# A two-layer transformer on one core: the sixth rotation of the next head projected behind the values

### Which function is being tuned?

```python
x = x + _L1_attn_ref(_layernorm(x, axis=-1), L1_attn_Wq, L1_attn_Wk, L1_attn_Wv, L1_attn_Wo)

def _L1_attn_ref(hidden_states, Wq, Wk, Wv, Wo):
    q = (hidden_states @ Wq).reshape(b, t, NH, D).transpose(0, 2, 1, 3)
    k = (hidden_states @ Wk).reshape(b, t, NKV, D).transpose(0, 2, 1, 3)
    v = (hidden_states @ Wv).reshape(b, t, NKV, D).transpose(0, 2, 1, 3)
    ...
    q = q * cos + _rotate_half(q) * sin
    k = k * cos + _rotate_half(k) * sin
    k = jnp.repeat(k, groups, axis=1)
    v = jnp.repeat(v, groups, axis=1)
    attn = jnp.einsum('bhtd,bhsd->bhts', q, k) * scale
    attn = jnp.where(causal, -jnp.inf, attn)
    attn = jax.nn.softmax(attn, axis=-1)
    out = jnp.einsum('bhts,bhsd->bhtd', attn, v)
    out = out.transpose(0, 2, 1, 3).reshape(b, t, NH * D)
    return out @ Wo
```

### What was edited?

The list that orders the projections is changed: the last rotation, unit 4 (the second query head's earlier rows), stands behind the four value blocks. While a head's first sequence is attended to (not in the first head, which keeps `MIXED_ORDER`), it moves from the last slot of the second block to the last slot of the third, and the value blocks each move one slot ahead. While the second sequence is, it moves from the last slot of the sixth block to the last slot of the eighth. The first projection of a head waits for the bank of what now stands last, a rotation.

```diff
 FIRST_ROTATED = [0, 1, 3, 5, 2, 4]
-UNIT_ORDER = FIRST_ROTATED + list(range(NROT, NPROJ))
+UNIT_ORDER = FIRST_ROTATED[:-1] + list(range(NROT, NPROJ)) + FIRST_ROTATED[-1:]
 MIXED_ORDER = [u for pair in zip(FIRST_ROTATED, range(NROT, NPROJ)) for u in pair] + FIRST_ROTATED[NVAL:]
...
                 if before is None:
-                    pe.wait_ge(v_taken, from_one(copies(g - 1, 0, NPROJ - 1)))
+                    pe.wait_ge(swapped_ready, from_one(rotations(g - 1, 0, UNIT_ORDER[-1])))
```

### What did one profiled run look like?

How to read it: one execution, slowest core, us unless ns; L and a number is a source line. 1 busy time by engine, 2 the same in 40 slices (tenths; PEclk the granted TensorE clock), 3 DMA queues, 4 the chain that set the end, 5 groups by cost and what they waited for, 6 DMA issues and landing times.

```text
span 958.6 us, 17538 instructions
## 1 busy us (share of the span) xinstructions
PE 896.4 (94%) x6217; PEld 581.8 (61%) x6217; DVE 725.4 (76%) x1499; ACT 616.4 (64%) x1245; POOL 359.1 (37%) x404
## 2 busy tenths in 40 slices
PE   3689999999999999999899999999999999999998
PEld 1312322232223222454788889988988899888897
DVE  7799999999999999578846554555455556797877
ACT  3257888888888888652856555555555555365765
POOL 5700000000000000131477869386929693247422
PEclk9779999999999999899999999999999999999999
DMA  2410011111000000000000000000000003000000
GB/s 69 132 56 28 30 46 52 39 32 36 25 17 18 24 4 1 18 1 1 19 1 1 1 18 1 2 1 17 1 1 2 1 1 89 1 1 13 12 12 12
DMA packets 23374, 20.10 MB, mean 21 GB/s; under 512 B 5176, under 2 KB 17440, under 8 KB 23288
## 3 DMA queue, kind: packets, MB, share of 16 engines
q1 hardware_dynamic: 23288, 18.99, 6.7%
HBM read 14.26 MB, written 4.59 MB: 20 GB/s over the span
## 4 chain that ended last, share of the span: by engine, by line
PE 64%; DVE 22%; POOL 6%; issue 4%; ACT 2%; DMA 1%; SPq 0%; DVEq 0%; POOLq 0%; ACTq 0%
DVE halves L837 15%; PE a_sum L2241 9%; PE summed L1051 7%; PE m_down L2497 6%; PE score_bank L1038 5%; PE a_turn L2224 4%; PE max_bank L998 4%; PE max_bank L1011 3%; PE a_scores L1746 3%; PE a_scores L1747 3%; PE a_scores L1748 3%; POOL a_crossed L1845 2%; POOL a_rotated L1847 2%; PE m_hid L2315 2%; PE m_hid L2316 2%
## 5 line engine op out<-in xcount | busy, mean ns | idle before, releaser
L962 ACT ACTIVATE probs<-score_bank 128x512 f32<-128x512 f32 x512 | 267.8, 602 | 75.7 <-PE score_bank L1038 75.5
L837 DVE TENSOR_REDUCE halves<-max_bank 128x2 f32<-128x1024 f32 x256 | 298.6, 1219 | 11.3 <-PE max_bank L998 9.2
L2241 PE MATMUL a_sum<-a_v,a_turned 128*128 128x128 f32 x1152 | 164.5, 280 | 2.4 <-ACT a_turned L2099 1.5
L1773 ACT ACTIVATE a_probs<-a_scores,a_lowest 128x896 f32<-128x896 f32 (+7 forms) x128 | 94.8, 741 | 102.7 <-DVE a_lowest L1768 101.9
L2241 PEld LDWEIGHTS a_sum<-a_v,a_turned 128*128 128x128 f32 x1152 | 144.8, 192 | 3.5 <-ACT a_turned L2099 2.1
L998 PE MATMUL max_bank<-k_stack,q_stack 48*128 48x512 bf16 x512 | 117.0, 397 | 25.2 <-DVE halves L837 25.0
L1051 PE MATMUL summed<-probs,v_tile 128*32 128x512 f32 x1024 | 138.3, 612 | 0.0
L1038 PE MATMUL score_bank<-q_stack,k_stack 50*128 50x512 bf16 x512 | 132.6, 386 | 4.0 <-ACT probs L962 2.3
L760 POOL COPY v_tile<-values 128x128 f32<-128x128 f32 x16 | 4.6, 292 | 304.0 <-PE summed L1051 303.6
L1768 DVE TENSOR_REDUCE a_lowest<-a_scores 128x1 f32<-128x896 f32 (+7 forms) x128 | 96.4, 755 | 28.2 <-PE a_scores L1750 26.8
L998 PEld LDWEIGHTS max_bank<-k_stack,q_stack 48*128 48x128 bf16 x512 | 25.2, 93 | 124.3 <-DVE halves L837 111.6
(11 more groups left out here) (350 smaller groups left out, 1619.2 us busy)
## 6 DMA issues: line engine op xcount, KB each, us to landing
rope<-in_rope SPq DMA_DIRECT2D x8, 256.0 KB, 3.0
rope<-in_L_ffn_mlp_w SPq DMA_DIRECT2D x8, 256.0 KB, 4.8
q_parts<-l_q_parts SPq DMA_DIRECT2D x2, 768.0 KB, 4.9
k_parts<-l_k_parts SPq DMA_DIRECT2D x2, 768.0 KB, 6.2
q_stack<-q_parts SPq DMA_DIRECT2D x30, 48.0 KB
k_stack<-k_parts SPq DMA_DIRECT2D x30, 48.0 KB
x<-in_L_attn_x SPq DMA_DIRECT2D x2, 512.0 KB, 4.2
q_stack<-shift SPq DMA_DIRECT2D x64, 2.0 KB
```

The lines of the kernel that those rows point to most:

```text
L837: dve.reduce_max(halves[:, u % 2, half, :].rearrange("p (x t) -> p x t", x=2)[:, :, qt], max_bank[place % RING][:, :, :], AX_X).then_inc(f ...
L962: act.activation(probs[:, step % PROBS, x, :], score_bank[e % SCORES][:, :], ACT.Exp, scale=SCALE0).then_inc(prob_ready, 1)
L1773: act.activation(probs[:, k % 2, c, 0:row_width(n)], row_of(n), ACT.Exp, bias=lowest[:, n % 8:n % 8 + 1], accum_out=weight[:, k % 4, c:c + ...
L2241: last_use = pe.matmul(sum_bank[:, c * P:(c + 1) * P], turned[:, m % SLOTS, i * P:(i + 1) * P], v[:, b, first + i, q, :], start=(first + i ...
```

### How long did it take before?

| what | before |
|---|---|
| median of three (lowest to highest) | 960.24 us (957.43 to 960.25) |
| profiled execution | 960.54 us |
| its span | 958.6 us |
| TensorE busy | 896.4 us (94%) |
| VectorE busy | 725.4 us (76%) |
| ScalarE busy | 616.4 us (64%) |
| GpSimd busy | 359.1 us (37%) |

### Faster or slower?

The edit hardly moved the run time (-0.28%).

| what | before | after |
|---|---|---|
| median of 12 executions on one chip (lowest to highest) | 959.67 us (956.83 to 960.27) | 956.21 us (953.97 to 957.64) |
| ratio, 95% interval | | 0.9972 (0.9961 to 0.9983) |
| profiled execution, its span | 960.54 us, 958.6 us | 957.41 us, 955.5 us |
| TensorE, VectorE busy | 896.4, 725.4 us | 895.4, 726.0 us |
| ScalarE, GpSimd busy | 616.4, 359.1 us | 618.6, 359.2 us |

What follows compares the result with a forecast made beforehand. TensorE was taken to bound the second attention (45.4 of 47.0 us busy), so only its gaps could be won back: 2.2 - 0.2 = 2.0 us less than 960.24, forecast 958.2 us, 8 times in 10 between 955.9 and 960.9.

Steps and rivals of the forecast that it cites:

- three of them, one in each head that has a next one: TensorE's waits at the next head's sixth rotation in the second attention: 3 x 0.73 = 2.2 us won back.
- the prediction's sum: Whole kernel: 2.2 us of closed TensorE gaps less 0.2 us charged, 2.0 us less than 960.24 us.
- the stretch within 0.3%: Whole kernel: time changes by no more than 0.3% either way, chance 0.67; faster beyond that 0.24, slower 0.09.
- GpSimd's later start: Next head's rotations on GpSimd begin about 1.7 us later, behind 4.8 us of added work; 0.2 us charged in all.
- VectorE held before the fifth rotation: In the next head's rotations, GpSimd's later start holds the fifth on VectorE for about half a microsecond.
- The way to the other side: Later GpSimd work holds TensorE about 1 us in each of three heads, gain gone: 963 us; slower by over 0.3%: 0.09.
- the last rotation, and the loads that wait for it: Last head: sixth rotation and the mixture's loads come some 12 us later; at most GpSimd waits, nothing charged.

### Why was the prediction right, and where it was not?

**The main cause.** The kernel became faster, by 2.7 us (ratio 0.9972), because TensorE no longer waits for the one PSUM bank of the projections behind the sixth rotation that it projects for the next head. The slots in a head's first half project the same head's second sequence, those in its second half the next head's first: six rotations and four value blocks, which ScalarE only copies. A rotation is a projection that VectorE straightens and ScalarE swaps, which frees the bank, and that GpSimd then finishes. GpSimd takes 4.8 us for one while TensorE projects one every 3 to 4 us in this part of a head. VectorE may run only two rotations ahead of GpSimd's sums, and so it was held for 3.6 to 3.8 us before the sixth, and ScalarE's swap and TensorE's next projection behind it. Two independent edits show it: with the rotation moved behind the value blocks TensorE's progress at that place improved by 1.02, 0.98 and 0.98 us in the three heads, and with a third buffer slot between VectorE and GpSimd and no reordering at all by 1.00, 0.97 and 0.96 us.

The Trainium skill, "Perfetto Trace Analysis", section Optimization Strategy, reads a gap that keeps repeating on the engine that should be saturated as a possible lack of buffers for the next tile; the run with three slots agrees: the gap closed, and the ratio was 0.9946 against the kernel before. "GPSIMD Engine Reference" of the Trainium skill, section Engine selection, has two-input elementwise work on GpSimd at about half of VectorE's speed; this trace agrees, 1.28 us against 0.69 us for a 128x512 f32 product.

**The place and the mechanism: right.** The prediction said that a change can only win back TensorE's gaps, and that three of them, one in each head that has a next one, would close. They closed, and with the whole change nothing else in the second attention moved by 0.1 us.

**The size of a gap: too small.** The prediction took 0.73 us, the idle time of TensorE's row, three times, 2.2 us. From start to start the gap was 0.98 us, and the three steps make 2.98 us. The idle time is counted from the modelled end of the product before, and here a following matmul that was ready started ahead of that end: 549.73 against 549.98 us after the change. The Trainium skill, "Perfetto Trace Analysis", section Tensor Engine Instruction (MATMUL, LD_WEIGHTS), says that the profiler estimates a matmul's end from the instruction's size instead of observing it; the 0.25 us of overlap here agree. With 2.98 in place of 2.2 us the prediction's sum (the gaps less 0.2 us) gives 2.8 us instead of 2.0, where 2.7 was measured by the ratio and 3.05 by the steps of the traces. The measured 956.21 us lies near the fast end of the stated range (955.9 to 960.9), and the 0.28% near the edge of the stretch within 0.3% that it held most likely.

**The half of the change within a head: left out, and the cost charged too low.** The change also moves the sixth rotation of the same head's second sequence behind the values. The prediction priced the next head's move alone, with 0.2 us for GpSimd's later start. It foresaw that start about 1.7 us later, where 1.3 us was measured, and VectorE held before the fifth rotation for about half a microsecond; measured were 0.40 us in the second head and nothing in the third and fourth. But with the next head's order alone changed, TensorE lost 4.0 us (1.34, 1.32 and 1.35) at the next place, the sixth rotation of the same head, and the kernel took 959.07 us, ratio 1.0009. The way to the other side that the prediction named, a pile-up on the next head's rotations of about 1 us a head, is real in kind and size; but it stands beside the gain of 1.0 us a head and not in its place, so that kernel did not come to 963 us. What stops it in the changed kernel is the other half, which takes the same head's sixth rotation out of GpSimd's backlog as well. By itself that half gained 0.85 us at its place; together with the first, 0.07 us is left of it. So the later start costs about 0.8 us even so (0.85 less 0.07, a difference between two kernels), not 0.2, and it is paid from a gain that the prediction did not have. That the total came out near the sum is in part luck: 0.8 us of cost, of which 0.2 was charged, and 0.85 us of gain that was left out nearly cancel.

**The last head: right that it costs nothing.** The prediction let the last rotation, and the loads that wait for it, come some 12 us later at no cost. VectorE straightened that rotation 11.4 us later (789.18 for 777.74 us), but GpSimd was done with it only 5.5 us later (795.83 for 790.34 us); the loads were issued behind it, and the weights were split at 803.35 us against 806.20 before, in step with the rest.

### What carries over to other kernels?

When a fast engine feeds a slow helper through a few buffers, moving one item of the helper's work later does not remove its backlog: follow it to the next place where the helper's work is dense, and move that too, or the gap only wanders (here a wait of 0.73 us went away, and one of 0.23 us grew to 1.07 us 40 us further on). Before reordering, try one more slot between the two, at 4 KB more per partition here; it closed the same gaps, and those within a head (0.50, 0.21 and 0.21 us) as well. To price a gap on a pipelined engine, take the distance from start to start and compare it with a place where the same pair of instructions runs without a wait.

### What did the runs show of the hardware that was not expected?

The step from a helper's backlog to a wait of TensorE is sharp here: with VectorE held for 2.33 us (second head, same head's place) TensorE's row shows 0.23 us of waiting, with 3.18 us it shows 1.07 us, so 0.85 us more on VectorE are 0.84 us more on TensorE. Of the same gap the progress of TensorE shows 0.25 us more than its row both times: 0.48 us for 0.23, 0.98 for 0.73. In the third and fourth heads a hold of 2.04 us left no wait in TensorE's rows at all, and removing it still gave 0.19 and 0.18 us. That fits waits which, at under the 0.25 us by which a ready matmul starts ahead of the modelled end, leave no idle time in the profile.

Ahead of the second attention, between 395 and 402 us, the granted clock of TensorE was 0.54 in the trace before the change, 0.56 in that after it, and 1.00, the higher of its two levels (2.4 GHz), in those of the same head's order alone and of the three slots. The same work around it took 22.50 us before the change and 19.32 us with three slots. These 3.2 us are more than the whole change is worth, so spans of single executions cannot price it, and pairs of the same instructions can.
